# A six-layer graph network on one core: the convolution passes with five stages instead of four, six row buffers, another order on TensorE and VectorE

### Which function is being tuned?

```python
def transformer_conv(x, src, dst, edge_attr, Wq, bq, Wk, bk, Wv, bv, We, Wskip, bskip):
    n = x.shape[0]
    q = (x @ Wq + bq).reshape(n, HEADS, C)      # HEADS = 4, C = 32
    k = (x @ Wk + bk).reshape(n, HEADS, C)
    v = (x @ Wv + bv).reshape(n, HEADS, C)
    e = (edge_attr @ We).reshape(-1, HEADS, C)  # edge_attr: 128 wide
    k_j = k[src] + e
    v_j = v[src] + e
    alpha = jnp.einsum('ehc,ehc->eh', q[dst], k_j) / jnp.sqrt(jnp.float32(C))
    amax = jax.ops.segment_max(alpha, dst, num_segments=n)
    expa = jnp.exp(alpha - amax[dst])
    denom = jax.ops.segment_sum(expa, dst, num_segments=n)
    attn = expa / (denom[dst] + 1e-16)
    out = jax.ops.segment_sum(attn[:, :, None] * v_j, dst, num_segments=n)
    return out.reshape(n, HEADS * C) + x @ Wskip + bskip
```

### What was edited?

The running maximum now takes a stage of its own: m finds it, and a new stage w, one turn later, subtracts it, takes the exponential and weighs the rows; the sums (o) follow one turn after that, so the pipeline has five stages. Rows have six buffers in place of four, with six gather semaphores, and scores three in place of two. VectorE's order in a turn is changed, with the weighing between link and the scans, and both the second half of the convolution and the scores after the scans. TensorE does all four group sums ahead of `turn_line`, `line_up` between them. The score transpose waits for the earlier superblock's `rising_made` in place of `arg_made`, `turn_top` also waits for `arg_made`, and `subtract_top` also waits for the scores of the superblock after its own to be transposed.

```diff
+CONV_ROWS = 6
@@ gather_rows
+        r = u % R
         hold(pool, sums_made, GPS * (u - R + 1))
...
-            pool.indirect_dma_start(out=rows[s % R][:, j, :], out_offset=None, in_=table,
+            pool.indirect_dma_start(out=rows[r][:, j, :], out_offset=None, in_=table,
...
@@ conv_edges
-        rows.append(p.buffer("rows3", (P, ST, W))[:, :, :])
+        rows += [p.buffer(f"rows{s}", (P, ST, W))[:, :, :] for s in range(RING - 1, CONV_ROWS)]
...
-        score = [p.buffer(f"score{s}", (P, HEADS, ST)) for s in range(2)]
+        score = [p.buffer(f"score{s}", (P, HEADS, ST)) for s in range(3)]
...
@@ turn_scores, TensorE
-                    hold(pe, arg_made, u)
+                    hold(pe, rising_made, u)
...
@@ turn_top, TensorE
                     hold(pe, drop_taken, u)
+                    hold(pe, arg_made, u)
...
@@ TensorE
-                def step(p, n, m, o):
+                def step(p, n, m, w, o):
+                    if o:
+                        sum_group(o, 0)
+                        sum_group(o, 1)
                     if m:
                         line_up(m)
                     if o:
-                        sum_group(o, 0)
-                        sum_group(o, 1)
+                        sum_group(o, 2)
+                        sum_group(o, 3)
                     if p:
                         bins = load_bins(pe, g, number(p))
                     if m:
                         turn_line(m)
                     if p:
                         spread_half(p, 0, bins)
-                    if o:
-                        sum_group(o, 2)
-                        sum_group(o, 3)
                     if m:
                         turn_top(m)
                     if p:
                         spread_half(p, 1, bins)
                     if n:
                         turn_scores(n)
-                stages(pe, step, 4)
+                stages(pe, step, 5)
@@ ScalarE
-                def step(p, n, m):
-                    if not m:
+                def step(p, n, m, w):
+                    if not w:
                         return
...
-                stages(act, step, 3)
+                stages(act, step, 4)
@@ subtract_top, VectorE
                     v.wait_ge(top_turned, u + 1)
+                    v.wait_ge(score_turned, min(u + 2, NSUPER))
...
@@ VectorE
-                def step(p, n, m, o):
+                def step(p, n, m, w, o):
+                    if w:
+                        subtract_top(w)
                     if m:
                         find_ends(m)
                     if n:
                         convolve_half(n, 0)
                     if o:
                         bins = load_bins(v, g, number(o))
                         add_sums(o, 0, bins)
                         add_sums(o, 1, bins)
                     if m:
                         link(m)
-                    if n:
-                        convolve_half(n, 1)
+                    if w:
+                        weigh_rows(w)
                     if m:
                         scan_both(m)
                     if n:
+                        convolve_half(n, 1)
                         make_score(n)
                     if o:
                         add_sums(o, 2, bins)
-                    if m:
-                        subtract_top(m)
-                    if o:
                         add_sums(o, 3, bins)
-                    if m:
-                        weigh_rows(m)
-                stages(v, step, 4)
+                stages(v, step, 5)
```

More of the change, by code:

```diff
@@ L971, in one @@
         for j in range(ST):
-            pool.indirect_dma_start(out=rows[s % R][:, j, :], out_offset=None, in_=table,
+            pool.indirect_dma_start(out=rows[r][:, j, :], out_offset=None, in_=table,
                                     in_offset=bass.IndirectOffsetOnAxis(ap=ring[:, s * ST + j:s * ST + j + 1], axis=0)
-                                    ).then_inc(gathered[s % R], 16)
+                                    ).then_inc(gathered[r], 16)
     for s in range(TURN):
@@ L1404, in conv_edges @@
         factor = [p.buffer(f"factor{s}", (P, HEADS)) for s in range(2)]
-        gathered, seen = g.gathered, p.gathers_before()
+        gathered, seen = g.gathered, p.gathers_before(CONV_ROWS)
         (ring_kept, w_in, half_ready, half_taken, score_made, score_turned, ends_found, line_made, linked_made, init_made,
@@ L1490, in turn_scores @@
                 def turn_scores(n):
-                    u, s = number(n), n[1] % 2
+                    u = number(n)
                     pe.wait_ge(score_made, u + 1)
-                    hold(pe, arg_made, u)
-                    pe.transpose(score_b, score[s][:, :, :].rearrange("p h t -> p (h t)"), g.ident[:, :]
+                    hold(pe, rising_made, u)
+                    pe.transpose(score_b, score[u % 3][:, :, :].rearrange("p h t -> p (h t)"), g.ident[:, :]
                                  ).then_inc(score_turned, 1)
@@ L1527, in sum_group @@
                 def sum_group(o, k):
-                    u, s = number(o), o[1]
+                    u, s = number(o), number(o) % CONV_ROWS
                     if k == 0:
@@ L1531, in sum_group @@
                         pe.wait_ge(weight_kept, u + 1)
-                        pe.wait_ge(onehot_in[s % 2], loads(o, 1))
+                        pe.wait_ge(onehot_in[u % 2], loads(o, 1))
                     if k % 2 == 0:
@@ L1535, in sum_group @@
                     for j in range(k * GT, (k + 1) * GT):
-                        ins = pe.matmul(sum_b[k], onehot[s % 2][:, j * P:(j + 1) * P], rows[s][:, j, D:W],
+                        ins = pe.matmul(sum_b[k], onehot[u % 2][:, j * P:(j + 1) * P], rows[s][:, j, D:W],
                                         start=j == k * GT, stop=j == (k + 1) * GT - 1)
                     ins.then_inc(sums_made, 1)
-                def step(p, n, m, o):
+                def step(p, n, m, w, o):
+                    if o:
+                        sum_group(o, 0)
+                        sum_group(o, 1)
                     if m:
@@ L1573, in scale_sums @@
                     ins.then_inc(sums_scaled, 1)
-                def step(p, n, m):
-                    if not m:
+                def step(p, n, m, w):
+                    if not w:
                         return
-                    u, s = number(m), m[1]
+                    u, s = number(w), number(w) % CONV_ROWS
                     act.wait_ge(top_turned, u + 1)
@@ L1581, in step @@
                     act.wait_ge(drop_taken, u + 1)
-                    act.activation(rate[s % 2][:, :], drop[:, :], ACT.Exp, scale=-1.0).then_inc(rate_made, 1)
+                    act.activation(rate[u % 2][:, :], drop[:, :], ACT.Exp, scale=-1.0).then_inc(rate_made, 1)
                     act.wait_ge(rate_made, u + 1)
-                    act.activation(factor[s % 2][:, :], rate[s % 2][:, :], ACT.Identity,
+                    act.activation(factor[u % 2][:, :], rate[u % 2][:, :], ACT.Identity,
                                    bias=g.cold[:, bass.ds(u, 1)], scale=g.hot[:, bass.ds(u, 1)]).then_inc(factor_made, 1)
@@ L1590, in step @@
                                    ).then_inc(weight_kept, 1)
-                    scale_sums(m, load_bins(act, g, u, 0, 1)[0])
-                stages(act, step, 3)
+                    scale_sums(w, load_bins(act, g, u, 0, 1)[0])
+                stages(act, step, 4)
             @block.vector
@@ L1630, in convolve_half @@
                 def convolve_half(n, half):
-                    u, s = number(n), n[1]
+                    u, s = number(n), number(n) % CONV_ROWS
                     if half == 0:
-                        v.wait_ge(gathered[s], seen[s] + 16 * ST * (n[0] + 1))
+                        v.wait_ge(gathered[s], seen[s] + 16 * ST * (u // CONV_ROWS + 1))
                     tiles = slice(half * (ST // 2), (half + 1) * (ST // 2))
@@ L1646, in make_score @@
                 def make_score(n):
-                    u, s = number(n), n[1]
+                    u, s = number(n), number(n) % CONV_ROWS
                     v.wait_ge(half_taken, 2 * u + 2)
-                    v.tensor_reduce(score[s % 2][:, :, :].rearrange("p h t -> p t h"),
+                    v.tensor_reduce(score[u % 3][:, :, :].rearrange("p h t -> p t h"),
                                     rows[s][:, :, 0:D].rearrange("p t (h c) -> p t h c", h=HEADS), AX, ALU.add
@@ L1653, in subtract_top @@
                 def subtract_top(m):
-                    u, s = number(m), m[1]
+                    u = number(m)
                     v.wait_ge(top_turned, u + 1)
+                    v.wait_ge(score_turned, min(u + 2, NSUPER))
                     hold(v, weight_kept, u)
-                    v.tensor_tensor(arg[:, :], score[s % 2][:, :, :].rearrange("p h t -> p (h t)"), top_b, ALU.subtract
+                    v.tensor_tensor(arg[:, :], score[u % 3][:, :, :].rearrange("p h t -> p (h t)"), top_b, ALU.subtract
```

(6 more changed lines are left out.)

### What does the profiler show before the change?

How to read it: one execution, slowest core, us unless ns; L and a number is a source line. 1 busy time by engine, 2 the same in 40 slices (tenths; PEclk the granted TensorE clock), 3 DMA queues, 4 the chain that set the end, 5 groups by cost and what they waited for, 6 DMA issues and landing times. The chain is left out here.

```text
span 12663.7 us, 169072 instructions
## 1 busy us (share of the span) xinstructions
PE 8474.6 (67%) x50988; PEld 6851.9 (54%) x50988; DVE 9118.0 (72%) x15379; ACT 3439.1 (27%) x7929; POOL 6770.1 (53%) x7047
## 2 busy tenths in 40 slices
PE   4555077886778877787737876267754888667884
PEld 3444035665356654566536665256543777667774
DVE  8666548995479974798757776578876777657776
ACT  0111033332333323333304554133331111101111
POOL 2777007773067750577507776067751666536663
PEclk8555588887888878888768887567766787778876
DMA  4333684443644446544507888022232777747775
GB/s 186 109 107 102 146 332 107 108 107 54 269 152 107 108 77 259 159 108 107 90 19 253 269 266 221 14 51 56 55 39 90 224 229 224 186 158 228 225 223 128
DMA packets 825742, 1884.50 MB, mean 149 GB/s; under 512 B 378601, under 2 KB 437430, under 8 KB 785512
## 3 DMA queue, kind: packets, MB, share of 16 engines
q0 software_dynamic: 306624, 795.04, 26.6%
q1 hardware_dynamic: 518312, 1079.56, 24.5%
HBM read 1284.84 MB, written 589.18 MB: 148 GB/s over the span
## 5 line engine op out<-in xcount | busy, mean ns | idle before, releaser
L972 POOL DMA_INDIRECT h<-table,edges_ring x3984 | 3767.8, 946 | 1548.9 <-issue 1160.5
L972 POOL DMA_INDIRECT edges_rows<-table,edges_ring x1512 | 1446.2, 957 | 548.2 <-issue 440.9
L1147 PE MATMUL bank<-h,edges_onehot 128*128 128x260 f32 (+1 forms) x5312 | 1601.9, 462 | 170.1 <-DVE h L1304 131.0
L1147 PEld LDWEIGHTS bank<-h,edges_onehot 128*128 128x128 f32 x5312 | 1195.9, 258 | 466.2 <-DVE h L1304 237.7
L2432 POOL DMA_INDIRECT rec<-dst,slots x782 | 840.3, 1075 | 433.8 <-issue 415.2
L1258 DVE TENSOR_TENSOR_SCAN bank<-edges_fresh,edges_top,bank 4x1024 f32<-4x1024 bf16 x440 | 1026.3, 2333 | 3.3 <-PE bank L1122 3.3
L1265 DVE TENSOR_TENSOR_SCAN edges_top<-edges_fresh,bank 4x1024 f32<-4x1024 bf16 x440 | 994.9, 2261 | 0.8 <-issue 0.5
L1122 PE MATMUL bank<-ident,edges_score 128*4 128x128 f32 x3520 | 642.9, 345 | 490.4 <-DVE edges_score L1298 488.7
L1486 PE MATMUL bank<-edges_w_e,edge_score 128*128 128x128 f32 x3520 | 878.0, 341 | 0.0
L961 POOL COPY edges_ring<-rel_idx 128x64 uint32<-128x64 uint32 (+1 forms) x42 | 10.3, 245 | 1616.6 <-POOLq L154 1616.5
L972 POOL DMA_INDIRECT acc<-table,edges_ring x664 | 689.9, 1039 | 253.1 <-issue 186.2
(11 more groups left out here) (416 smaller groups left out, 19777.0 us busy)
## 6 DMA issues: line engine op xcount, KB each, us to landing
table<-x SPq DMA_DIRECT2D x154, 1040.0 KB, 8.0
edge_score<-edge_feat SPq DMA_DIRECT2D x220, 512.0 KB, 4.2
edges_onehot<-onehot_d SPq DMA_DIRECT2D x220, 512.0 KB, 3.6
table<-h SPq DMA_DIRECT2D x77, 1040.0 KB, 7.9
table<-source_typed_rows SPq DMA_DIRECT2D x63, 1040.0 KB, 8.1
h<-table,edges_ring POOLq DMA_INDIRECT x3984
onehot_d<-edges_onehot SPq DMA_DIRECT2D x110, 512.0 KB, 3.6
flip_d<-edges_onehotT SPq DMA_DIRECT2D x110, 512.0 KB
```

Of the source, the lines that this page charges most:

```text
L972: pool.indirect_dma_start(out=rows[s % R][:, j, :], out_offset=None, in_=table, in_offset=bass.IndirectOffsetOnAxis(ap=ring[:, s * ST + j: ...
L1147: ins = pe.matmul(sum_b[k % 3], onehot[s][:, j, :], rows[s][:, j, A0:W], start=j == k * GT, stop=j == (k + 1) * GT - 1)
```

### What were the times without the change?

| what | value |
|---|---|
| median of three runs | 12654.36 us |
| profiled execution: its own time, its span | 12665.49 us, 12663.7 us |
| busy share of the span: PE, DVE, ACT, POOL | 67%, 72%, 27%, 53% |
| mean DMA rate over the span | 149 GB/s |
| first and last start of L1657 (once for each of the 220 superblocks) | 9756.8 us, 12556.8 us |
| 11300 to 12550 us, second convolution: DVE, PE, POOL busy | 913.65, 976.80, 774.79 us |
| the same stretch: granted TensorE clock, DMA share, GB/s | 0.79, 0.74, 219 |
| one turn, 10500.00 to 10512.46 us: PE, DVE, POOL busy | 10.30, 8.86, 7.54 us |
| L1657 in that turn and in the next starts at | 10501.39 us, 10513.85 us |

### Faster or slower?

New time over old: 0.9746, so faster.

The kernel with the change takes 12328.68 us (median of four runs, 12325.55 to 12329.39) against 12653.62 us for the one before: a ratio of 0.9746, 95% interval 0.9733 to 0.9758, or 325 us less. (The ratio is the one on record; the two medians alone give 0.9743.) The profiled execution has a span of 12326.2 us.

What follows compares the result with a forecast made beforehand. VectorE was taken to set the turn in the convolution passes. Removing 2.5 us of waits and adding 1.4 us saves about 1.1 us over 220 turns, 242 us, less 20 us of filling: 12430 us, range 12280 to 12560 us.

Steps and rivals of the forecast that it cites:

- the sums' inputs are ready a turn earlier: Convolution passes: the extra stage takes VectorE's wait for the second pair of sums, 1.65 us a turn, off its path.
- the later exponential: Convolution passes: the exponential gets half a turn to run, taking VectorE's wait of 0.45 us a turn off its path.
- Late gathers: Convolution passes: six buffers let gathers run further ahead, taking VectorE's waits of 0.44 us a turn off its path.
- The new wait: VectorE waits for scores transposed behind the second spread: 0.6 us at full clock, 2.4 us at the lower, likely 1.4 us.
- GpSimd was said not to stop the gain: Eight gathers follow each other every 1.25 us, 10 us a turn, so GpSimd doesn't stop the gain.
- The forecast turn of 11.1 us: Convolution passes: the turn falls by about 1.1 us, to 11.1 us.
- 20 us of filling: Two more turns of filling the pipeline cost about 20 us of the gain.
- The way in which it might have been slower: Denser TensorE keeps to the lower clock: 12.4 us a turn, kernel about 12710 us; chance of slower 0.04.

### Why the prediction held in its range, and where it failed

The change splits the running maximum and the weighing of the rows into two stages of a pipeline of superblocks, adds row buffers, and reorders TensorE and VectorE. It was forecast to save 224 us and saved 325 us.

**The main cause is one move in TensorE's order.** VectorE had waited 1.67 us of each turn, on average, for the second pair of group sums. TensorE had that pair behind the small matmuls that wait for VectorE's link and behind the first spread of queries. The change puts it ahead of both. That move alone, in the kernel with the old four stages and four buffers, gave a ratio of 0.9748 against 0.9746 for the whole change. With everything else of the change kept and only that move undone the kernel took 1.0074 of the time before. The move worked in two ways. With the pair late VectorE waited for it only in turns below the full clock: spread and pair took 5.55 us there against 3.9 us of VectorE's work in the meantime, and 2.95 us at the full clock. Ahead of both, the pair is off that path. And far more turns ran wholly at the full clock: 9 of 152 before, 87 with the whole change, 122 with the move alone. The mean turns wholly at the full clock and the others took 9.72 and 11.99 us before, 9.80 and 10.62 us with the whole change, 9.74 and 11.67 us with the move alone. An estimate from these: had their numbers stayed at 9 and 143, the whole change would have taken 1.3 us off the turn in place of 1.7 us, the move alone 0.3 us in place of 1.7 us. The Trainium skill, page Perfetto Trace Analysis, section Tensor Engine Instruction, says that TensorE's queue "has limited reorder", as it can pull weight loads ahead of matmuls in flight; in every trace here the matmuls of the first pass's body began in the order of the program, the pair's in the kernel before at 10511.04 us, behind the spread's last at 10510.61 us.

**The step that failed: "the sums' inputs are ready a turn earlier".** The prediction saw the wait, priced it rightly at 1.65 us, and gave it to the extra stage. Readiness wasn't the trouble: the first pair of the same superblock, with the same inputs, had been summed earlier in the turn (at 10504.68 us, the second pair at 10511.04 us), and with no stage added the move alone cut VectorE's wait for sums from 126.6 to 12.7 us in 900 us. A look at where the pair stood in TensorE's step, not at when its inputs came, would have told the two apart. The same holds for the later exponential: its wait, 34.1 us in 900 us, is gone with the stage, but the move alone had cut it to 5.8 us.

**Late gathers, said to cost 0.44 us a turn, cost next to nothing in the body of a pass.** Averaged over a stretch that held the end of a pass, a few long stalls looked like a cost of every turn. In 76 turns of the body the waits on gathers into the first three buffers were 3.2 us. Six buffers alone gave a ratio of 0.9987 (0.9976 to 0.9997).

**The new wait was put at 1.4 us and is 0.74 us in the body.** Its mechanism was right: the second spread starts only when VectorE has taken the second half of the convolution, and the scores are transposed behind it. It was priced at 0.6 us at the full clock and 2.4 us at the lower. In the 87 turns wholly at the full clock it was 0.37 us, in the other 65 it was 1.11 us. The size also assumed that TensorE would alternate between its two clock levels as before. The granted clock rose instead from 0.80 to 0.91, and to 0.96 with the one move alone. TensorE's waits for a turn stayed at 2.2 to 2.3 us with that move (169 us over 76 turns, 201 us over 89), while its busy time fell from 9.6 to 7.9 us, as much as the turn. No run held the clock fixed, so how much of the gain it carries stays open beyond the estimate above.

**GpSimd was said not to stop the gain; it does, though another limit stands right behind.** The forecast turn of 11.1 us left GpSimd's 10 us room. The real one, 10.17 us, stands on it: eight indirect gathers, 1.25 us from one to the next, and the index copies make 10.14 us, with 5.7 us of waits for buffers in 900 us. The Trainium skill, page Perfetto Trace Analysis, section What "DMA-bound" means, counts a solid issuing track as a bound of its own, apart from the data movement; the trace agrees: GpSimd was busy for 675 us of 900 us and spent nearly all the rest in the 0.3 us gaps between gathers, at a DMA share of 0.79. This is the likely reason why three orders of work, the change, the one move alone, and the change with the second spread early, land within 0.1% of each other (0.9746, 0.9748, 0.9753). A copy of 0.36 us more on GpSimd lengthened the two passes by 41.6 us. But one gather of eight left out shortened the body turn by only 0.15 us: VectorE's path is the next limit, at 10.0 us on average. In the kernel with the one move alone the shortest turns took 9.23 us; with the whole change the shortest took 9.66 us. So the new order with its wait for the scores costs VectorE more than the old one. Behind GpSimd this doesn't show.

**The sum.** Forecast: 1.1 us a turn over 220 turns, less 20 us of filling. Measured: a turn of 12.0 us, not 12.2, down to 10.5 us averaged over the passes, filling and last turns included, 338.7 us together. The spans of the two profiled executions differ by as much, 337.5 us; the medians differ by 325 us, since the profiled execution before was itself 12 us above its median. The way in which it might have been slower, TensorE at its lower clock at 12.4 us a turn, a figure given without its terms, didn't come about: the denser work went with a higher clock, and the turns that weren't wholly at the full clock took 10.62 us.

### What carries over to other kernels?

When engine A waits for engine B, look first at what stands ahead of the awaited work in B's own order, and only then at when its inputs are ready; a move of three lines may do what another pipeline stage was built for. Compare the turns at the full clock with the others: a wait that stands in the one kind only is priced by the clock too. Try each part of a restructuring alone: here the stage and the buffers brought nothing beside the move, with GpSimd's issue as the floor under both. Before giving a wait a price per turn, take a stretch without the start and the end of the pass; and add up the engine that seems to have slack, its gaps between instructions included, since it is the floor of whatever is gained elsewhere.

### What did the runs show of the hardware?

- TensorE's granted clock followed the order of its work. With nearly the same matmuls a turn it was 0.80 with the pair late in both the old and the new pipeline (0.81 in the latter) and 0.91 to 0.96 with the pair ahead. TensorE's busy time for a turn fell from 9.6 us (728.71 us over 76 turns) to 7.9 us (698.89 us over 89) by the one move. Turns wholly at the full clock, of 152: 9 before, 15 in the new pipeline with the pair late, 62 to 87 in the new pipeline with the pair ahead, 122 in the old pipeline with it ahead.
- An indirect gather of 128 rows held GpSimd for 0.95 us and came every 1.25 us, in the body at a DMA share of 0.73 as at 0.82, and the same near the end of a pass; a copy put between superblocks took partly the place of such a gap, 0.16 us for 0.36 us of copy.
- The last turns of a pass are slow, before the change as after it: the last six of the first pass after it took 91.6 us (10798.1 to 10889.7 us), 15.3 us each. Near their start the DMA engines are busy throughout but move less. Windows of the kernel before and after there, in the first pass:

```profile
10990.00:11040.00 50.00, 30.34 (x203) 28.26 (x202) 27.16 (x64) 5.86 (x27) 22.69 (x24) 0.71 1.00 155
```

```profile
10790.00:10840.00 50.00, 28.19 (x175) 26.33 (x176) 24.02 (x58) 5.78 (x26) 30.67 (x33) 0.64 0.98 151
```

A share of 1.00 at 155 GB/s against 0.73 at 226 GB/s in the body: what slows the transfers there stays open. The change left these turns as they were, 88.6 and 89.0 us in the two passes before against 91.6 and 87.5 us after. With seven gathers of eight they took 67.6 and 64.5 us, so most of what the missing gather saved lies there and not in the body.
